# Another issue order, on all five engines, for a four-layer graph network on eight cores

## The edit

No instruction is added or taken away, and the zero products stay with their steps. The steps stand in another order in the lists of TensorE, ScalarE, VectorE and GpSimd. In the head, `0:fold_values/1` goes ahead of `0:rows0`, `0:fold_qk3` goes behind `3:rows0`, and VectorE takes `0:bias_terms/0` ahead of `0:qk_weights`. In the middle, both `1:turn_silu` go ahead of `3:project1`. At the end, TensorE takes `3:spread3/1` and `3:spread3/0` ahead of `2:attend3`, and `3:values3` behind it. On GpSimd, `own_terms`, `x_terms` and `limits` of several graphs change places. The PSUM banks follow the new list.

```diff
     tensor="""
-        0:fold_qk 0:fold_qk3 0:rows0 0:fold_values/1 0:offsets0 0:fold_values/0 0:turn_K0 1:rows0 0:values/2 1:offsets0
-        0:values/1 0:spread0/0 2:rows0 0:spread0/1 0:fold_bias 0:values/0 0:values/3 1:values/0 2:offsets0 1:values/3
...
-        1:hidden2/1 0:turn_silu/1 2:project1 0:turn_silu/0 1:hidden2/0 0:project2 3:aggregate1 2:aggregate2 3:hidden1
-        2:hidden2/0 3:project1 0:turn_x3 1:turn_silu/0 1:turn_silu/1 0:rows3 2:hidden2/1 0:offsets3 1:project2
-        3:aggregate2 0:values3 0:turn_K3 3:hidden2/1 3:hidden2/0 0:spread3/1 1:turn_x3 2:turn_silu/0 2:turn_silu/1
...
-        1:spread3/1 2:rows3 0:attend3 2:offsets3 3:turn_x3 1:spread3/0 0:turn_out3 3:rows3 2:turn_K3 3:offsets3
-        2:spread3/1 2:values3 3:values3 2:spread3/0 3:turn_K3 1:attend3 3:spread3/0 1:turn_out3 2:attend3 3:spread3/1
-        2:turn_out3 3:attend3 3:turn_out3""",
+        0:fold_qk 0:fold_values/1 0:rows0 1:rows0 0:fold_values/0 0:offsets0 0:values/2 0:values/1 0:turn_K0
+        1:offsets0 0:fold_bias 2:rows0 0:spread0/2 3:rows0 0:fold_qk3 0:values/0 0:spread0/0 1:turn_K0 2:offsets0
+        3:offsets0 1:values/1 0:spread0/1 0:values/3 1:values/0 1:values/3 0:spread0/3 0:attend/0 0:attend/1
...
+        1:aggregate2 2:hidden1 1:hidden2/1 0:turn_silu/0 2:project1 0:turn_silu/1 1:hidden2/0 0:project2 3:aggregate1
+        2:aggregate2 3:hidden1 2:hidden2/0 1:turn_silu/1 1:turn_silu/0 3:project1 0:turn_x3 2:hidden2/1 0:rows3
+        1:project2 0:offsets3 3:aggregate2 0:turn_K3 0:values3 3:hidden2/1 3:hidden2/0 2:turn_silu/0 1:turn_x3
...
+        3:project2 1:turn_K3 2:turn_x3 1:spread3/1 1:spread3/0 2:rows3 0:attend3 3:turn_x3 2:offsets3 2:values3
+        3:rows3 0:turn_out3 2:turn_K3 2:spread3/1 3:offsets3 1:attend3 2:spread3/0 1:turn_out3 3:spread3/1 3:turn_K3
+        3:spread3/0 2:attend3 3:values3 2:turn_out3 3:attend3 3:turn_out3""",
     scalar="""
-        0:value_weights/1 0:exponentials0 0:value_weights/0 0:factors0 0:values/2 1:exponentials0 0:values/1 0:edges0/0
...
-        0:tanh2/1 1:sum2 0:tanh2/0 2:relu1 3:tanh0 1:squares/1 0:silu_T/1 0:silu_T/0 1:squares/0 3:norm/T 3:sum1
-        1:tanh2/1 2:sum2 1:tanh2/0 3:relu1 2:squares/0 0:x3_T 1:silu_T/0 1:silu_T/1 2:squares/1 0:exponentials3
...
-        3:x3_T 0:out3_T 2:exponentials3 1:edges3/0 2:factors3 2:edges3/1 3:exponentials3 2:edges3/0 1:out3_T 3:factors3
-        2:values3 3:values3 3:edges3/0 2:out3_T 3:edges3/1 3:out3_T""",
+        0:value_weights/1 0:value_weights/0 0:exponentials0 0:values/1 0:values/2 0:factors0 1:exponentials0
+        0:bias_high 0:edges0/2 0:values/0 0:edges0/0 0:edges0/1 1:values/1 1:factors0 1:values/3 0:values/3 0:edges0/3
...
+        0:tanh2/0 0:tanh2/1 1:sum2 2:relu1 3:tanh0 1:squares/1 0:silu_T/0 0:silu_T/1 1:squares/0 3:norm/T 3:sum1
+        1:tanh2/1 2:sum2 1:tanh2/0 3:relu1 1:silu_T/0 0:x3_T 2:squares/0 1:silu_T/1 2:squares/1 2:tanh2/1 3:sum2
...
+        1:edges3/0 3:x3_T 0:out3_T 2:exponentials3 2:factors3 2:values3 2:edges3/1 3:exponentials3 1:out3_T 2:edges3/0
+        3:factors3 3:edges3/0 3:values3 2:out3_T 3:edges3/1 3:out3_T""",
     vector="""
-        0:qk_weights 0:bias_terms/0 0:kmax0 0:bias_terms/1 0:logits0 0:bias_terms/2 0:qk3_weights 0:limits 1:kmax0
-        1:logits0 0:bias_terms/3 1:split0 2:kmax0 0:bias0 1:limits 0:weights0/0 2:logits0 0:weights0/1 0:weights0/2
...
+        0:bias_terms/0 0:qk_weights 0:kmax0 1:kmax0 0:bias_terms/1 0:logits0 0:bias_terms/2 0:bias_terms/3 1:logits0
+        0:limits 2:kmax0 0:bias0 3:kmax0 1:split0 0:qk3_weights 2:logits0 3:logits0 0:weights0/0 0:weights0/1
...
     gpsimd="""
-        0:split0 0:x_terms 2:limits 1:x_terms 0:bias_rest 2:split0 0:residual0 0:own_terms 0:rsqrt/T 3:split0 2:x_terms
-        0:bias1 3:limits 1:rsqrt/T 1:own_terms 3:x_terms 0:rsqrt/C 2:residual0 2:own_terms 1:rsqrt/C 2:rsqrt/T 0:rms
-        3:own_terms 3:residual0 3:rsqrt/T 2:rsqrt/C 1:rms 1:bias2 3:bias1 0:rsqrt/D 3:rsqrt/C 2:rms 1:rsqrt/D 3:rms
-        2:bias2 2:rsqrt/D 1:split3 3:rsqrt/D 2:split3 0:residual3 3:split3 0:rsqrt/F 1:residual3 1:rsqrt/F 2:rsqrt/F
+        0:split0 0:own_terms 0:x_terms 0:bias_rest 1:x_terms 2:limits 2:split0 0:residual0 3:limits 3:split0 0:rsqrt/T
+        0:bias1 2:x_terms 1:rsqrt/T 1:own_terms 3:x_terms 0:rsqrt/C 2:own_terms 2:residual0 0:rms 2:rsqrt/T 1:rsqrt/C
+        3:own_terms 3:residual0 3:rsqrt/T 2:rsqrt/C 1:rms 1:bias2 3:bias1 0:rsqrt/D 3:rsqrt/C 2:rms 2:bias2 1:rsqrt/D
+        3:rms 2:rsqrt/D 1:split3 3:rsqrt/D 2:split3 0:residual3 3:split3 0:rsqrt/F 1:residual3 1:rsqrt/F 2:rsqrt/F
         3:rsqrt/F""",
 )
```

More of the change, by code:

```diff
@@ L55 @@
     tensor="""
-        0:fold_qk 0:fold_qk3 0:rows0 0:fold_values/1 0:offsets0 0:fold_values/0 0:turn_K0 1:rows0 0:values/2 1:offsets0
-        0:values/1 0:spread0/0 2:rows0 0:spread0/1 0:fold_bias 0:values/0 0:values/3 1:values/0 2:offsets0 1:values/3
-        0:spread0/2 0:spread0/3 1:turn_K0 1:values/1 3:rows0 0:attend/0 0:attend/1 1:values/2 3:offsets0 0:attend/3
-        1:spread0/1 0:attend/2 1:spread0/0 2:values/1 1:spread0/3 0:attend/4 1:spread0/2 2:values/2 2:turn_K0
-        0:attend/5 2:values/3 2:values/0 1:attend/1 1:attend/0 2:spread0/0 2:spread0/1 1:attend/2 1:attend/3
@@ L66 @@
-        2:hidden2/0 3:project1 0:turn_x3 1:turn_silu/0 1:turn_silu/1 0:rows3 2:hidden2/1 0:offsets3 1:project2
-        3:aggregate2 0:values3 0:turn_K3 3:hidden2/1 3:hidden2/0 0:spread3/1 1:turn_x3 2:turn_silu/0 2:turn_silu/1
-        1:rows3 2:project2 3:turn_silu/1 1:offsets3 3:turn_silu/0 0:spread3/0 3:project2 1:values3 1:turn_K3 2:turn_x3
-        1:spread3/1 2:rows3 0:attend3 2:offsets3 3:turn_x3 1:spread3/0 0:turn_out3 3:rows3 2:turn_K3 3:offsets3
-        2:spread3/1 2:values3 3:values3 2:spread3/0 3:turn_K3 1:attend3 3:spread3/0 1:turn_out3 2:attend3 3:spread3/1
@@ L71 @@
-        2:turn_out3 3:attend3 3:turn_out3""",
-    scalar="""
-        0:value_weights/1 0:exponentials0 0:value_weights/0 0:factors0 0:values/2 1:exponentials0 0:values/1 0:edges0/0
[L74 to L78, removed]
-        0:tanh2/1 1:sum2 0:tanh2/0 2:relu1 3:tanh0 1:squares/1 0:silu_T/1 0:silu_T/0 1:squares/0 3:norm/T 3:sum1
-        1:tanh2/1 2:sum2 1:tanh2/0 3:relu1 2:squares/0 0:x3_T 1:silu_T/0 1:silu_T/1 2:squares/1 0:exponentials3
-        2:tanh2/0 3:sum2 0:factors3 2:tanh2/1 3:squares/1 0:values3 3:squares/0 1:x3_T 2:silu_T/0 2:silu_T/1 3:tanh2/1
-        3:tanh2/0 0:edges3/1 3:silu_T/0 1:exponentials3 3:silu_T/1 0:edges3/0 2:x3_T 1:factors3 1:edges3/1 1:values3
-        3:x3_T 0:out3_T 2:exponentials3 1:edges3/0 2:factors3 2:edges3/1 3:exponentials3 2:edges3/0 1:out3_T 3:factors3
-        2:values3 3:values3 3:edges3/0 2:out3_T 3:edges3/1 3:out3_T""",
@@ L85 @@
-    vector="""
-        0:qk_weights 0:bias_terms/0 0:kmax0 0:bias_terms/1 0:logits0 0:bias_terms/2 0:qk3_weights 0:limits 1:kmax0
-        1:logits0 0:bias_terms/3 1:split0 2:kmax0 0:bias0 1:limits 0:weights0/0 2:logits0 0:weights0/1 0:weights0/2
[L88 to L99, removed]
@@ new lines @@
+        0:fold_qk 0:fold_values/1 0:rows0 1:rows0 0:fold_values/0 0:offsets0 0:values/2 0:values/1 0:turn_K0
+        1:offsets0 0:fold_bias 2:rows0 0:spread0/2 3:rows0 0:fold_qk3 0:values/0 0:spread0/0 1:turn_K0 2:offsets0
+        3:offsets0 1:values/1 0:spread0/1 0:values/3 1:values/0 1:values/3 0:spread0/3 0:attend/0 0:attend/1
+        1:spread0/1 0:attend/2 0:attend/3 2:values/1 2:turn_K0 1:spread0/0 1:spread0/2 0:attend/5 1:spread0/3
+        1:values/2 0:attend/4 2:values/2 2:values/3 2:values/0 1:attend/1 1:attend/0 2:spread0/0 2:spread0/1
@@ new lines @@
+        1:attend/2 2:spread0/2 1:attend/3 1:attend/5 1:attend/4 3:values/1 0:aggregate1 3:values/2 2:spread0/3
+        3:turn_K0 3:values/3 3:spread0/0 0:hidden1 2:attend/1 2:attend/0 0:project1 2:attend/3 3:spread0/2 2:attend/2
+        3:spread0/1 3:values/0 2:attend/4 2:attend/5 1:aggregate1 0:aggregate2 3:spread0/3 1:hidden1 0:hidden2/0
+        3:attend/0 0:hidden2/1 1:project1 3:attend/3 3:attend/1 3:attend/5 3:attend/2 2:aggregate1 3:attend/4
+        1:aggregate2 2:hidden1 1:hidden2/1 0:turn_silu/0 2:project1 0:turn_silu/1 1:hidden2/0 0:project2 3:aggregate1
@@ new lines @@
+        2:aggregate2 3:hidden1 2:hidden2/0 1:turn_silu/1 1:turn_silu/0 3:project1 0:turn_x3 2:hidden2/1 0:rows3
+        1:project2 0:offsets3 3:aggregate2 0:turn_K3 0:values3 3:hidden2/1 3:hidden2/0 2:turn_silu/0 1:turn_x3
+        2:turn_silu/1 0:spread3/1 1:rows3 2:project2 1:values3 1:offsets3 3:turn_silu/0 3:turn_silu/1 0:spread3/0
+        3:project2 1:turn_K3 2:turn_x3 1:spread3/1 1:spread3/0 2:rows3 0:attend3 3:turn_x3 2:offsets3 2:values3
+        3:rows3 0:turn_out3 2:turn_K3 2:spread3/1 3:offsets3 1:attend3 2:spread3/0 1:turn_out3 3:spread3/1 3:turn_K3
@@ new lines @@
+        3:spread3/0 2:attend3 3:values3 2:turn_out3 3:attend3 3:turn_out3""",
+    scalar="""
+        0:value_weights/1 0:value_weights/0 0:exponentials0 0:values/1 0:values/2 0:factors0 1:exponentials0
```

(26 more changed lines are left out.)

## The computation

```python
def _L0_gnn_ref(feats, adj_mat, fc_w, fc_b, q_w, q_b, k_w, k_b, fp_w, fp_b):
    feat_proj = (feats @ fc_w + fc_b).reshape(bs, n, HEADS, dim).transpose(0, 2, 1, 3)
    logits = q + jnp.swapaxes(k, -1, -2)          # q = feat_proj @ q_w + q_b, k alike
    masked = logits + (1.0 - adj_mat[:, None]) * NEG
    attn = jax.nn.softmax(jax.nn.leaky_relu(masked, negative_slope=0.01), axis=-1)
    out = (attn @ feat_proj).transpose(0, 2, 1, 3).reshape(bs, n, HEADS * dim)
    return jax.nn.sigmoid(out @ fp_w + fp_b + feats)
def _L1_gnn_ref(x, adj, eps, W1, b1, W2, b2):
    h = (1.0 + eps) * x + jnp.einsum('bnm,bmd->bnd', adj, x)
    return jax.nn.relu(h @ W1 + b1) @ W2 + b2
def _L2_gnn_ref(x, adjacency, epsilon, W1, b1, rms_weight, W2, b2):
    agg = epsilon * x + jnp.einsum('bnm,bmd->bnd', adjacency, x)
    h = jax.nn.silu(_rmsnorm(jnp.einsum('bnd,dh->bnh', agg, W1) + b1, rms_weight))
    return jnp.einsum('bnh,hd->bnd', h, W2) + b2
def _L3_gnn_ref(x, adj, W, a):                    # 4 heads of 32 features, slope 0.2
    attn = jax.nn.softmax(jnp.where(adj[:, None, :, :] > 0, leaky(e_i + e_j), NEG_INF), axis=-1)
    return einsum('bhnm,bhmd->bhnd', attn, h)     # heads side by side
x = _layernorm(x + _L0_gnn_ref(x, adj, ...), axis=-1)
x = _layernorm(x + _L1_gnn_ref(x, adj, ...), axis=-1)
x = _layernorm(x + _L2_gnn_ref(x, adj, ...), axis=-1)
x = _layernorm(x + _L3_gnn_ref(x, adj, ...), axis=-1)
```

## Where the time went without the edit

| what | value |
|---|---|
| time, three runs | 133.86 us (133.81 to 133.97) |
| profiled execution, span of the slowest core | 131.9 us |
| spans of the 8 cores | 130.7 to 131.9 us |
| mean granted TensorE clock, die 0 and die 1 | 0.988, 0.987 |
| TensorE busy | 119.7 us (91%) |
| VectorE busy | 114.8 us (87%) |
| ScalarE busy | 92.0 us (70%) |
| GpSimd busy | 53.5 us (41%) |
| chain that ended last, by engine | PE 76%, ACT 9%, DVE 8%, issue 3% |
| fpw_sb: issued at 2.11 us, landed after | 6.2 us |

### One profiled run, no edit

How to read it: one execution, slowest core, us unless ns; L and a number is a source line. 1 busy time by engine, 2 the same in 40 slices (tenths; PEclk the granted TensorE clock), 3 DMA queues, 4 the chain that set the end, 5 groups by cost and what they waited for, 6 DMA issues and landing times.

```text
span 131.9 us, 2709 instructions; the slowest of 8 cores (130.7 to 131.9 us)
## 1 busy us (share of the span) xinstructions
PE 119.7 (91%) x789; PEld 90.0 (68%) x794; DVE 114.8 (87%) x387; ACT 92.0 (70%) x223; POOL 53.5 (41%) x95
## 2 busy tenths in 40 slices
PE   6999999999999999999999999999998797888710
PEld 2388555878689867999898969769586664655210
DVE  6718699997999999999999989499789997999981
ACT  4003599999999699787904584955799669999300
POOL 2000449015007880492194458723343525182341
PEclk9999999999999999999999999999999999999996
DMA  4999982000000000000000000000000000001012
GB/s 111 223 272 230 232 316 76 0 0 0 7 0 0 0 0 7 0 0 2 0 5 0 0 0 2 2 5 0 0 0 0 5 0 0 0 0 45 2 40 80
DMA packets 4574, 5.49 MB, mean 42 GB/s; under 512 B 336, under 2 KB 3920, under 8 KB 4560
## 3 DMA queue, kind: packets, MB, share of 16 engines
q1 hardware_dynamic: 4560, 5.32, 15.3%
HBM read 4.79 MB, written 0.52 MB: 40 GB/s over the span
## 4 chain that ended last, share of the span: by engine, by line
PE 76%; ACT 9%; DVE 8%; issue 3%; POOLq 1%; DVEq 0%; POOL 0%; ACTq 0%
PE bank L540 22%; PE bank L527 11%; PE bank L552 5%; PE bank L579 5%; DVE Wt L962 3%; ACT Wt L727 3%; PE bank L652 3%; PE bank L624 3%; PE bank L510 3%; PE bank L570 3%; PE bank L596 3%; PE bank L488 3%; PE bank L477 2%; PE bank L561 2%; PE bank L587 2%
## 5 line engine op out<-in xcount | busy, mean ns | idle before, releaser
L727 ACT ACTIVATE Wt<-bank,minus_E,E 128x256 f32<-128x256 f32 x96 | 46.1, 578 | 0.4 <-PE bank L510 0.2
L962 DVE SCALAR_TENSOR_TENSOR Wt<-Wt,E,limit 128x256 f32<-128x256 f32 x96 | 44.3, 524 | 0.1
L540 PE MATMUL bank<-G,Wt 128*128 128x129 f32 x256 | 31.8, 276 | 0.0
L540 PEld LDWEIGHTS bank<-G,Wt 128*128 128x128 f32 x256 | 30.3, 191 | 1.6 <-issue 1.1
L527 PE MATMUL bank<-Wp,xT 128*128 128x512 f32 x32 | 16.2, 602 | 0.0
L984 DVE SCALAR_TENSOR_TENSOR zsum<-bank,rden,zsum 128x128 f32<-128x128 f32 x56 | 15.5, 343 | 0.3
L1161 POOL TENSOR_TENSOR row_R<-row_R 40x256 f32<-40x256 f32 (+1 forms) x6 | 4.7, 787 | 18.6 <-ACT row_R L699 18.5
L683 ACT COPY G<-bank 128x512 f32<-128x512 f32 x16 | 9.4, 602 | 0.9 <-PE bank L527 0.8
L510 PE MATMUL bank<-row_R,select 72*128 72x256 bf16 x48 | 9.1, 277 | 0.7 <-POOL row_R L1164 0.6
L624 PE MATMUL bank<-Wt,V 128*64 128x256 f32 x64 | 9.2, 390 | 0.2 <-DVE Wt L962 0.2
L1129 POOL TENSOR_TENSOR x_twice<-zsum,x_twice 128x256 f32<-128x256 f32 x3 | 3.1, 1029 | 14.6 <-ACT zsum L744 14.6
(11 more groups left out here) (145 smaller groups left out, 237.8 us busy)
## 6 DMA issues: line engine op xcount, KB each, us to landing
adjT<-adjT SPq DMA_DIRECT2D x4, 256.0 KB, 9.7
late_sb<-late SPq DMA_DIRECT2D x1, 833.0 KB, 12.9
rows_sb<-row_pack SPq DMA_DIRECT2D x1, 704.0 KB, 10.9
xT<-xT SPq DMA_DIRECT2D x4, 128.0 KB, 7.4
fpw_sb<-fpw SPq DMA_DIRECT2D x1, 512.0 KB, 6.2
x_in<-x SPq DMA_DIRECT2D x4, 128.0 KB, 11.2
out<-x SPq DMA_DIRECT2D x4, 128.0 KB, 1.8
fold_sb<-fold SPq DMA_DIRECT2D x1, 320.0 KB, 3.7
```

The lines of the kernel that those rows point to most:

```text
L540: mm = pe.matmul(out_bank[:, k:k + GV], Wt[p][:, m, h, n * P:(n + 1) * P], G[p][:, m, h, :], start=m == 0, stop=m == NB - 1)
L727: nc.scalar.activation(weight_buffer[s][p][:, m, h, :], bank(g, f"spread{s}", c)[:, k * N:(k + 1) * N], ACT.Relu, scale=E[s][p][:, m, h:h ...
L962: nc.vector.scalar_tensor_tensor(out=w, in0=w, scalar=E2[s][p][:, m, h:h + 1], in1=limit[g][:, m, :], op0=ALU.add, op1=ALU.min).then_inc(s ...
```

## Measured

The kernel needs nearly the same time, 0.33% less.

| | before | after |
|---|---|---|
| time, median of 20 runs each | 133.79 us (133.63 to 133.97) | 133.43 us (132.84 to 133.88) |
| ratio, 95% interval | | 0.9967 (0.9956 to 0.9979) |
| span of the profiled execution | 131.9 us | 131.4 us |

The change makes the kernel 0.33% faster, 0.4 us. The forecast was 0.85 us. The single times also spread over 1.04 us where those of before spread over 0.34.

The account below looks back on a forecast made before the run. TensorE was taken as the bound, busy 119.7 of 131.9 us. Terms of 0.3 + 0.75 + 0.1 gave 1.15 us at best, cut to 0.85 for the dense tail: 133.0 us predicted, range 131.9 to 134.4.

Parts of the forecast that it names:

- The sum of 1.15 us: Whole kernel: 0.3 us from the head, 0.75 from the middle and 0.1 from GpSimd's additions, at best.
- TensorE as the bound, with only its gaps to fill: Whole kernel: TensorE busy 119.7 of 131.9 us; with unchanged instructions, only filling its gaps or shortening the tail can gain.
- The head: Head: fold_values/1 runs right behind fold_qk, as fpw_sb landed near 8.5 us, filling a wait for key weights; 0.3 us.
- The turns of graph 1: Middle: put ahead of 3:project1, their first half fills the gap during ScalarE's relu1; 0.6 to 0.9 us less.
- GpSimd, forecast at 0.2 us at most in the tail: Tail: moving GpSimd's additions shortens VectorE's lengthened weight tiles, 2.13 against 1.90 in a run of four; at most 0.2 us.
- The tail, forecast to take back 0.3 us: End of the kernel: dense VectorE work loses part of the 1.15 us, leaving 0.85 us.
- the strongest way to the other side: End: 3:values3 waits behind 2:attend3, its copy precedes 2:out3_T and 3:edges3/1 on ScalarE; 0.8 to 1 us longer, slower 0.24.

## Afterwards

### Why the direction was right and the size was not

The forecast was 0.85 us less, to 133.0 us. The measured time is 133.43 against 133.79 us. The range of 131.9 to 134.4 us held it. The sum of 1.15 us that the forecast called the best took middle values for the turns and for GpSimd; with their upper ends it is 1.4. That it came out faster was in part luck: the step with the largest gain loses time when it is made alone.

**The main cause.** The new order up to 91 us, where TensorE sets the pace, is worth about 1.0 us, and the rest of the new order gives back about 0.6 us. A kernel with the new order up to 91 us and the old one behind took 132.74 us, at a ratio to before of 0.9925 (0.9912 to 0.9937). The whole new order has 0.9967. What gives back is two things together: the order of TensorE, ScalarE and VectorE behind 91 us, and one GpSimd addition (the bias of graph 2's second network) that the new list puts at 89.5 us. With the old order of the three engines behind 91 us alone the kernel took 133.16 us, with the addition put back alone 133.41 us, with both 132.74.

**Where the time up to 91 us was won.** From the last product of fold_qk to that of aggregate2, the last step of TensorE that all kernels reach at 91 us, before took 82.9 us, the new head alone 82.4 (on the cores with no wait for fpw_sb), the whole new order 81.6 and the same without the early addition 81.3. Between 84 and 87 us, the 16 products of project1 and of the turns of graph 1 took 2.27 us in before and 1.76 in after, 0.51 less. The other 0.6 us between the head and aggregate2 are not located.

**TensorE as the bound, with only its gaps to fill: the bound right for the first 91 us, the gaps not.** With the new head alone the kernel took 133.49 us against 133.87. But TensorE's busy time showed no gap: 80.50 of the 80.50 us from 9.5 to 90 us in before. The gain lies in products that follow each other sooner, 554 of them and not 547 in the same 80.50 us.

**The head, forecast at 0.3 us: right in size.** It measured 0.38 us. The assumption that the tile fpw_sb, which fold_values needs, is there in time was too easy: it landed up to 7.3 us after its issue, and fold_values began up to 1.4 us behind fold_qk. What this cost is not isolated. Putting fold_values/1 behind two other steps, with no wait for fpw_sb, left the time at 133.45 us, but that order takes 0.5 us more where there had been no wait (82.1 us to aggregate2 against 81.6).

**The turns of graph 1, forecast at 0.6 to 0.9 us: this step failed.** It was the largest term of the sum. It put both turns ahead of 3:project1, to fill the time of ScalarE's relu1. Moved alone, they made the kernel slower, 134.09 us and a ratio of 1.0019 (1.001 to 1.0028). The forecast read a piece of the chain on ScalarE, relu1 of 0.82 us, as idle time of TensorE. But the chain only names what released a step last. TensorE was busy with hidden2 in the meantime: for 15.00 of the 15.00 us from 80 to 95 on core 1, and on core 2, where the forecast had read the chain, it was idle for at most 0.18 us ahead of project1, as the record of hidden2's last product is missing there:

```profile
85.25 1.13 PE L570 MATMUL bank<-late_sb,hid1T 128*128 128x128 f32 x8 [0.18 <-ACT hid1T L753]
```

The step it left out is what the turns covered where they stood, ScalarE's 0.38 us copy of x3T. Moved alone, they won 0.51 us in their own and project1's products and lost 0.76 us at rows3, which waited for the copy; TensorE was busy for 14.45 of the 15 us. In the whole new order a product of hidden2 covers the copy instead, so there the 0.51 us stand, somewhat less than the 0.6 to 0.9 forecast and for another reason.

**GpSimd, forecast at 0.2 us at most in the tail: wrong in place.** The mean weight tile fell from 524 to 499 ns, so 96 tiles give 2.4 us of VectorE, and no run shows that they moved the end, nor that GpSimd's additions had lengthened them. The addition that did matter met no weight tile: at 89.5 us GpSimd's 0.73 us addition stood beside VectorE's norm of graph 3, and its second tile took 869 ns and not 338, with aggregate2 waiting. The Trainium skill, SBUF — State Buffer, section "Who interferes with whom", says that VectorE and GpSimd share a pair of ports to SBUF, and that when VectorE is in a mode that uses both of its pairs, whoever issues first has the shared one for its whole instruction and the other blocks. The trace fits the blocking: VectorE's tile ended at 90.31, just behind the addition's end at 90.23. It shows neither the mode nor who was first, as the tile's recorded start, 89.44 us, lies 0.06 us ahead of the addition's. On all eight cores of after this tile is as long, and on none where the addition stands elsewhere. Moved away, the addition freed 0.3 us at 91 us, which was taken back behind (133.41 us). With the old order behind 91 us on the three other engines, the addition's old place was worth 0.3 to 0.4 us (133.16 to 132.74 us; the intervals of the two ratios just touch).

**The tail, forecast to take back 0.3 us, with 0.8 to 1 us as the strongest way to the other side.** The rest of the new order took back about 0.6 us, so this way was partly real. Its stated mechanism, the copy of 3:values3 ahead of 2:out3_T, was not tried alone. The runs showed two others: GpSimd's addition, which lies ahead of the tail, and a late store. The new tail issues the store of graph 1 only 5.1 us behind that of graph 0, where it was 6.4. On some cores a 16 KB packet of instructions then meets it at 125.5 to 126.0 us. The store took 3.9 us instead of 1.8 to 2.1 on two of eight cores, and on one core of another kernel with the new tail 4.5 us, which held the last norm back by 0.57 us; the stores of 3.9 us held nothing back. As the time is that of the slowest core of eight, this can explain a spread that came with the new tail (1.04 us) and went with the old one (0.24 us in six executions). In 8 of the 20 executions of the new order one core ended 0.5 to 0.8 us behind the next, and in none of the 12 with the new order up to 91 us and the old tail; no trace of those eight was kept, so it is not shown that it was the store. The Trainium skill, Runtime: NRT & Kernel Launch, section "Instruction fetch mechanics", calls the cost of crossing such a 16 KiB boundary mostly hidden. The traces agree in that the last norm moved on one core only, the one with the store of 4.5 us.

**What stays open.** Whether the last 0.27 us, between the old and the new order of three engines behind 91 us, is the late store or the order; why even the old tail takes 34.0 us from aggregate2 to turn_out3 behind the new middle and 33.5 behind the old one; and which moves between 24 and 91 us bring the 0.6 us that neither the head nor project1 and the turns account for.

### What to carry to other kernels

A link of the chain on another engine is not a gap of the bound engine: before a step is moved to fill one, read the bound engine's busy time in that stretch, and ask what the moved step was covering where it stood. A busy time without a break is no proof that nothing can be won: compare how long the same products take from the first to the next step (project1 and the turns, 2.27 against 1.76 us). Judge a new order by stretches, with the old order spliced in behind a mark; here the part up to 91 us was worth 1.0 us and the rest cost 0.6. The lists of several engines form one order, and a list of one engine put back alone (136.54 us) says little about that engine.

### What was not expected of the hardware

A store of 128 KB that usually lands in 1.8 to 2.1 us took 3.6 to 4.5 us on six cores where a 16 KB packet of the instruction queue, which took 0.9 to 1.9 us, started within its transfer; on four others with such a packet it did not. Two stores of graph 0 that met one took 2.8 and 3.0 us. And with all other lists alike, the place of one 0.73 us addition on GpSimd lengthened a 338 ns tile of VectorE to 869 ns.
